# Two more experts summed on TensorE instead of by adding DMA transfers, in both expert stages of a transformer block

### What does this kernel compute?

```python
scores = softmax(xf @ w_cls.T)
_, topk_idx = top_k(scores + bias, K)              # K = 8
w = take_along_axis(scores, topk_idx); w = w / (w.sum(-1) + EPS) * SCALE
routed = topk_idx < E                              # E = 32 real experts
w_r, w_z = where(routed, w, 0), where(routed, 0, w)
buf = zeros((E, CAP, H)).at[ids_s, pos].set(x_exp[order], mode='drop')   # CAP = 128
g, u = split(einsum('ech,ehf->ecf', buf, w_gate_up), 2)
y = einsum('eci,eih->ech', silu(g) * u, w_down)
y_exp = ...                                        # y of each token's experts
out = einsum('tk,tkh->th', w_r, y_exp) * (1 + w_z.sum(-1))

x = x + 0.5 * ffn(layernorm(x)); x = x + attn(layernorm(x)); x = x + 0.5 * ffn(layernorm(x))
```

### What was edited?

Experts 3 and 6 move from `SCATTERED` to `COMBINED`. So 26 adding transfers instead of 28 are issued in each of the two stages, the sum of a token tile takes 12 products of 128x256 instead of 8, VectorE builds six tables per pair of tiles instead of four (three in each of two experts' turns) and makes the low part of six outputs instead of four, and the first token tile is summed at expert 11 instead of 10. As the transfers go over the three tables in turn, the last one into the first table is now that of expert 30 and no longer that of expert 31.

```diff
-COMBINED = (0, 1, 2, 4)
+COMBINED = (0, 1, 2, 3, 4, 6)
 SCATTERED = [e for e in range(E) if e not in COMBINED]
 SUMS = 3
 SUM_OF = [n % SUMS for n in range(len(SCATTERED))]
 PAIR = 2 * P
-SUM_AT = [10 + m for m in range(NT)]
+SUM_AT = [11 + m for m in range(NT)]
...
                 for m in range(NT):
                     if m % 2 == 0 and e == SUM_AT[m] - 2:
-                        mark_tokens(m // 2, range(0, 2))
+                        mark_tokens(m // 2, range(0, 3))
                     if m % 2 == 0 and e == SUM_AT[m] - 1:
-                        mark_tokens(m // 2, range(2, 4))
+                        mark_tokens(m // 2, range(3, 6))
                     if e == SUM_AT[m] + 1:
                         add_sum(m)
```

### What does the profiler show before the change?

One profiled execution on the slowest core, in us unless ns is written; L12 is line 12 of the kernel. 1 busy time (PEld: TensorE's weight loads), 2 busy tenths in 40 slices (PEclk: granted clock), 3 DMA queues, 4 the chain that ended last, 5 costly groups with the idle time before them and its releaser, 6 DMA issues. The chain is left out here.

```text
span 1667.1 us, 29190 instructions
## 1 busy us (share of the span) xinstructions
PE 1528.7 (92%) x9302; PEld 1281.8 (77%) x9302; DVE 1267.7 (76%) x2853; ACT 984.5 (59%) x2444; POOL 384.3 (23%) x323
## 2 busy tenths in 40 slices
PE   7793799999998999999989999999999999998890
PEld 4692578888887888888878888888788888875690
DVE  6664887878777878788778788787888787867554
ACT  2121676666766676766766766666767677652230
POOL 1684502020205020202140202011301012000782
PEclk9797899999999999999999999999999999999895
DMA  9787200000000000000000000000000000009788
GB/s 309 203 226 172 89 7 1 6 0 6 0 14 3 7 1 6 0 6 7 7 2 7 1 6 3 3 7 7 1 7 4 3 3 0 1 3 297 207 198 226
DMA packets 85474, 85.87 MB, mean 52 GB/s; under 512 B 8448, under 2 KB 82304, under 8 KB 85376
## 3 DMA queue, kind: packets, MB, share of 16 engines
q1 hardware_dynamic: 74240, 67.87, 12.9%
q0 software_dynamic: 11136, 16.78, 5.3%
HBM read 56.82 MB, written 27.82 MB: 51 GB/s over the span
## 5 line engine op out<-in xcount | busy, mean ns | idle before, releaser
L1249 PE MATMUL at_o<-at_pt,at_vv 128*128 128x512 f32 (+3 forms) x1920 | 496.1, 380 | 5.9 <-DVE at_pt L1397 5.4
L1222 PE MATMUL at_s<-at_kt,at_qt 128*128 128x512 f32 (+3 forms) x1920 | 480.8, 376 | 12.9 <-ACT at_prob L1124 7.7
L1131 ACT ACTIVATE at_pt<-at_t 128x512 fp32r<-128x512 f32 (+3 forms) x640 | 339.0, 537 | 234.3 <-PE at_t L1238 231.7
L1124 ACT ACTIVATE at_prob<-at_s,at_neg_max 128x512 f32<-128x512 f32 (+3 forms) x640 | 396.9, 627 | 114.2 <-DVE at_neg_max L1379 96.1
L1397 DVE TENSOR_TENSOR at_pt<-at_t,at_pt 128x512 fp32r<-128x512 f32 (+3 forms) x640 | 381.8, 606 | 106.6 <-ACT at_pt L1131 104.0
L1374 DVE TENSOR_REDUCE at_row_max<-at_s 128x1 f32<-128x512 f32 (+2 forms) x576 | 345.3, 618 | 80.7 <-PE at_s L1222 77.0
L1222 PEld LDWEIGHTS at_s<-at_kt,at_qt 128*128 128x128 f32 x1920 | 322.1, 190 | 55.6 <-ACT at_prob L1124 12.2
L1249 PEld LDWEIGHTS at_o<-at_pt,at_vv 128*128 128x128 f32 x1920 | 314.8, 190 | 53.0 <-DVE at_pt L1397 12.9
L1238 PE MATMUL at_t<-ident,at_prob 128*128 128x128 f32 x2176 | 330.2, 274 | 1.3 <-DVE at_vv L1364 1.3
L1067 POOL TENSOR_TENSOR at_swapped<-at_swapped,at_sin 128x512 f32<-128x512 f32 x80 | 107.0, 1337 | 946.9 <-ACT at_swapped L1101 946.6
L1238 PEld LDWEIGHTS at_t<-ident,at_prob 128*128 128x128 f32 x2176 | 262.8, 141 | 53.8 <-issue 2.2
(11 more groups left out here) (198 smaller groups left out, 1391.7 us busy)
## 6 DMA issues: line engine op xcount, KB each, us to landing
ffn_wgu<-in_L_ffn_w_gate_up_dram SPq DMA_DIRECT2D x16, 1024.0 KB, 6.8
ffn_acc_dram<-zeros SPq DMA_DIRECT2D x6, 2176.0 KB, 17.4
ffn_acc<-ffn_acc_dram SPq DMA_DIRECT2D x24, 512.0 KB, 8.7
ffn_wd<-in_L_ffn_w_down_dram SPq DMA_DIRECT2D x16, 512.0 KB, 8.8
ffn_row_dram<-ffn_xn SPq DMA_DIRECT2D x8, 512.0 KB, 7.8
x<-in_L_attn_x_dram SPq DMA_DIRECT2D x4, 512.0 KB, 5.7
at_wq_raw<-in_L_attn_w_aq_dram SPq DMA_DIRECT2D x16, 128.0 KB, 2.1
at_wo_raw<-in_L_attn_w_ao_dram SPq DMA_DIRECT2D x16, 128.0 KB, 2.0
```

The lines of the kernel that those rows point to most:

```text
L1124: nc.scalar.activation(prob[(a // NB) % 2][:, a % NB, k0:k1], score_bank(a, ch)[:, 0:k1 - k0], ACT.Exp, bias=neg_max[:, a % STATS:a % STAT ...
L1131: nc.scalar.activation(pt[:, item_no(i, j) % SLOTS, 0, c0:], t_bank[bank_of(kind, (what, which))][:, c0:], ACT.Copy).then_inc(t_hi, 1)
L1222: ins = pe.matmul(out, qt[:, qi, a * P:(a + 1) * P], kt[:, ki, k0:k1], start=m == 0, stop=m == 2 and ch < i)
L1249: ins = pe.matmul(o_bank[:, c0:], vv[:, vi, j, :], pt[:, slot, pi, c0:], start=m == 0 and j == 0, stop=m == 2 and j == NB * (i + 1) - 1)
```

### How long did it take before?

| | us |
|---|---|
| median of 3 runs | 1668.99 (1666.9 to 1669.96) |
| profiled execution, its own time | 1669.19 |
| its span | 1667.1 |
| busy in the span: PE | 1528.7 (92%) |
| busy: DVE | 1267.7 (76%) |
| busy: ACT | 984.5 (59%) |
| busy: POOL | 384.3 (23%) |

### Faster or slower?

The edit hardly moved the run time (+0.45%).

The changed kernel is slower: 1675.85 us (median of 5 runs, 1674.34 to 1679.61) against 1667.95 us (5 runs, 1666.9 to 1669.96); ratio 1.0045, 95% interval 1.0034 to 1.0055.

A forecast was written before the change was run, and what follows sets the result against it. GpSimd's adding transfers were taken to set each stage's end, TensorE close behind. At best 5.55 us saved per stage against 7.6 added on TensorE, with the backlog eaten, gave about +0.5 us in sum: 1669.5 us, no change, range 1665.5 to 1673.5.

The forecast's parts named there:

- GpSimd's adding transfers set the end of the stage, with TensorE close behind: End of an expert stage: the last expert's output waits 6.94 us before GpSimd issues its transfer.
- four more products for each of 16 tiles cost 7.6 us: TensorE while tiles are summed: four more products add an estimated 0.475 us per tile, 7.6 us for 16 tiles.
- counting nothing for the rest of the change: Before the first sum: summing one expert later hides some TensorE time, VectorE's added tables and low parts eat that; counted nothing.
- the backlog is eaten and the stage ends where it did: End of each expert stage: TensorE's added time uses up GpSimd's backlog; -0.3 to +1 us, twice, in sum about +0.5 us.
- the reload would start about where it had: Stage end: expert 30's transfer, which the reload awaits, lands at 1640.2 to 1640.5 us, against 1640.46 before.
- the wait for the last transfer but one: Start of the reload: it waits for the last transfer but one, a gain of a third 1.85 us.
- two issues less on GpSimd: GpSimd in each stage: two issues of 1.85 us each removed; with the earlier reload at best 5.55 us per stage.
- The way that was named for a slower kernel: First sum 2 us later, behind VectorE's added work and slow products; about 2 us more per stage, 1673.5 us; slower: 0.2.

The follow-up runs named there:

- the changed kernel's second trace: The changed kernel timed and traced once more with nothing altered, beside the kernel before: 1676.81 us, ratio 1.0055 (1.0038 to 1.0071).

### Why the time rose where no change was forecast

The main cause is the products on TensorE. Four more per token tile keep it 7.6 us longer in each stage, and nothing that the change takes away is worth as much. When the changed kernel kept its 26 adding transfers and was cut back from 12 to 8 products per tile, it took 1666.89 us instead of 1676.81, just under the kernel before (ratio 0.9988, 0.9978 to 0.9997); 12 products alone, put into the kernel before, took that from 1668.74 to 1674.74 us. By the traces, with the times of the two expert stages added, the products cost 7.1 us with 28 transfers (342.39 to 349.52 us) and 6.0 to 6.5 with 26 (341.00 to 346.95 and 347.53 in two traces). Fewer transfers and the new turn over the tables gave back 1.4 us with 8 products and 2.0 to 2.6 with 12. What is left is 4.6 to 5.1 us of the 7.9 by which the median rose, where the prediction had about 0.5; the rest, by the traces, is attention, which comes last below.

Point by point:

- That GpSimd's adding transfers set the end of the stage, with TensorE close behind: right. The backlog between the last output and its transfer fell from 6.9 us to 1.4, and the waits of adding transfers for outputs rose from 3.4 to 10.7 us in the second stage.
- That four more products for each of 16 tiles cost 7.6 us: right for the steady rate (2.97 us per expert instead of 2.49). The last output came 8.0 us later in the second stage and 8.3 to 9.0 in the first, so counting nothing for the rest of the change was 0.4 to 1.4 us per stage too low.
- That the backlog is eaten and the stage ends where it did, within -0.3 to +1 us: here the prediction failed; the stages ended 2.1 to 2.9 us later. It was nearly right that the reload would start about where it had, 0.6 to 0.7 us later in the second stage and 1.3 to 1.9 in the first. What it left out is that this earlier reload is a slower one. It took the wait for the last transfer but one as a gain of a whole issue, 1.85 us; but then the last adding transfer still runs beside the first load of the reload, which took 5.1 to 5.4 us instead of 3.9 to 4.1. So 1.0 to 1.5 us per stage were missing. With the last transfer put back into the first table, the reload waited for it, and its first load took 3.9 to 4.0 us; the stages were 0.5 to 0.7 and 1.2 to 1.6 us longer, and that, not 1.85, is what not waiting is worth. The median hardly moved (1676.89 against 1676.81 us).
- That two issues less on GpSimd are worth 3.7 us, and 5.55 with the earlier reload: that bound was far off. In the changed kernel cut back to 8 products, where TensorE was nearly as early as before, the last transfer was issued 0.9 us earlier in the second stage and 0.2 us later in the first, and the reload started 2.6 and 1.5 us earlier. Experts 3 and 6 lie early, where GpSimd waits for outputs anyway; it can't begin with expert 5's transfer before that output is there (67.3 us after the start of the stage, against 62.6 for expert 3's before).
- The way that was named for a slower kernel, VectorE's added work ahead of the first sum, was at most a small part. All of that work stayed in the kernel cut back to 8 products: the last output came 0.7 and 1.8 us later than in the kernel before, and the time was that of the kernel before. There the backlog hides such a delay; with 12 products it is inside the 0.4 to 1.4 us per stage named above.
- Not foreseen at all: attention, which the change doesn't touch, took 0.9 and 2.8 us more in the two traces of the changed kernel. Nearly all of it is lost at two turns of attention's outer loop, where TensorE idles 2.2 to 3.7 us and its granted clock is low behind the first turn for a time that differs from trace to trace (a mean of 1.00, 0.79 or 0.62 to 0.64 over 8 us). Whether the place of the instructions in the program or chance from run to run decides it is not shown: with 64 tiny products more behind each stage, where TensorE is idle, attention became 2.8 us longer with 8 products per tile and 2.9 to 4.8 us shorter with 12, but these are single traces, and runs of one kernel lie up to 5.9 us apart. How much of the 7.9 us it is in the median stays open; 2.8 to 3.3 are left when the stages' 4.6 to 5.1 are taken off.

### What carries over to other kernels?

A backlog hides the added work of another engine only down to the gap that the end of the chain needs: of 6.9 us here some 5.5 could be used, and the products asked for 7.6 in each stage. So price both sides of such a trade at the end of the stage, where the last output and the last transfer meet, and take work off the queue that is late there: taken off at the stage's start, where the queue waits anyway, it brought almost nothing here (no run took it off at the end). A load that may start before the last transfer has landed runs beside it, so count the load at its price in company. And set the stages of two traces beside each other before a median is explained: a stage that the change doesn't touch moved by up to 2.8 us here, more than either expert stage lost to the slower load.

### What did the runs show of the hardware?

The first 512 KB load of the reload from DRAM became usable after 3.9 to 4.1 us with no adding transfer beside it, and after 4.8 to 5.5 us beside one adding transfer of 128 rows, in all eight traces.

At the turns of attention's outer loop, blocks of instructions arrive by DMA. In 4 us around the start of the first turn's idle time the kernel before moved one packet of its queue q8, and the changed kernel's second trace two (queue, packets, MB, share):

```profile
q8 instruction: 1, 0.02, 1.5%
```

```profile
q8 instruction: 2, 0.03, 4.5%
```

Packets of this queue are 16 KB; where two of them came within 1.5 us of each other at a turn, TensorE idled 2.78 to 3.71 us, else 2.19 to 2.77. The Trainium skill, "Runtime: NRT & Kernel Launch", section "Instruction fetch mechanics", says that blocks of 16 KB are fetched ahead in sequence, and that a taken branch whose target isn't held must wait for a fetch. The packets of these traces agree in their size. That a fetch already under way makes the wait longer is not shown, as no run here forced it; in the changed kernel's second trace it was ScalarE's output that ended TensorE's 3.24 us, and ScalarE had itself idled 2.72 us there, waiting for nothing that the profile shows.

In the changed kernel's second trace TensorE's granted clock fell to 0.50 (1.2 GHz) behind such a turn, so that the turn cost more than its idle time: the three products behind it took 1.64 us instead of 0.95. It doesn't fall behind each turn: in two of the eight traces the granted clock stayed at 1.00 (2.4 GHz) through the 8 us behind the first turn, after 2.55 and 2.78 us of idle time.
